# Attention stage of a fused MoE / linear-attention / MoE kernel: row statistics taken two batches ahead and rows loaded one step ahead

## The chip, the cores and the metric

The kernel runs on one core of one Trainium2 chip. The metric is device time in microseconds (us) of one launch, the median of three runs. The engines of the core work side by side, each on its own queue of instructions: TensorE (PE: matmuls and transposes), VectorE (DVE), ScalarE (ACT), GpSimd (POOL) and SyncE (SP, which issues most transfers). They are kept in step by semaphores.

## The reference

Input x is 8 batches of 512 rows of 256 floats. Three blocks follow one another, each on the layer-normed rows and added to them:

```python
x = x + 0.5 * ffn(layernorm(x), wg, w1, b1, w2, b2)          # top-1 gate, 8 experts
x = x + attn(layernorm(x), Wq, bq, Wk, bk, Wv, bv, Wo, bo, R)
x = x + 0.5 * ffn(layernorm(x), wg, w1, b1, w2, b2)

# ffn: each token goes to the expert of its largest gate, in order of the tokens,
# up to capacity 1.25 * 4096 / 8 = 640 an expert
h = relu(dispatched @ w1 + b1); expert_out = h @ w2 + b2       # 256 -> 1024 -> 256
y = gate * expert_out[slot of the token]                        # 0 where none was left

# attn: 16 heads of 16
f(t) = exp(t/4 @ R - 0.5 * sum((t/4)**2))                       # q' = f(q), k' = f(k)
kv = einsum('bhnd,bhne->bhde', k', v)
out = (q' @ kv) / (sum(q') + 1e-8);  return out @ Wo.T + bo
```

## The kernel before, in words

Five stages follow one another in each engine's program: the routing of the first block, its 8 experts, the attention over 8 batches with the routing of the third block in between, the 8 experts of the third block, the end. The change touches the attention stage alone.

A batch is 4 tiles of 128 rows. The attention stage is a pipeline of steps 0 to 9; the helper `steps` runs the first steps and the last as plain code and the ones between in a loop whose body holds two steps. In step n each engine works at three batches at once: batch n (called early: projections to q, k and v, feature map), batch n-1 (late: kv product, output, output projection, sum with the rows, and the statistics of the routing) and batch n-2 (placed: choice of the expert and of the slot). Each engine's order within a step is written out by hand in a function `attend`, and an engine takes its instructions strictly in that order.

What the prediction speaks of, in VectorE's `attend` of step n:

- `norm_stats` (L1237): 4 `bn_stats` (L1243, tile a_st) and 4 `bn_aggr` (L1248, a_mv) over x1, the rows of a batch, for the attention's layer norm. It waits for the load of these rows. In step n it stands at the very start and is for batch n+1.
- kv (L1278): the kv product of batch n-1 out of PSUM, times a mask; TensorE's output product (L933) waits for it. Then a_xT_lo (L1284), `route_choose` (L1063 to L1079), whose r_oh starts TensorE's `counts` (L821), and the projections of q and k queue on TensorE behind these.
- xb (L1323): rows plus output bias, the last reader of x1 of batch n. vt (L1328).
- `norm_shift` (L1255): the other half of the layer norm's statistics, for batch n+1; GpSimd's `norm_rstd` (L575, L579) comes between the two, and on GpSimd it stands behind the four indirect scatters of batch n-2 (L535). ScalarE's `norm` (L694) waits for it.
- L1341: the sum with the attention's output, for batch n-1. `route_stats` (L1031, L1041): 4 `bn_stats` and 4 `bn_aggr` over these new rows. GpSimd's `route_rstd` (L517, L519) follows, VectorE's `route_shift` (L1054) waits for it, and ScalarE's `route_norm` (L618) waits for that. Behind it ScalarE's queue holds kt (L744), the evacuation of the transposed rows (L629) and a_xT_hi (L714) of the next step; `route_low` (L1048, r_xT_lo) on VectorE waits for L629 and ends the step.

SyncE's part of the stage is `load_x1` (L436 to L442: the rows of a batch into one of two buffers, free when the batch two before has passed `norm` and xb) and `store_x2` (L444 to L447: the finished rows out, once L1341 has written them). The lines quoted are the order at SyncE and the end of VectorE's step:

```python
            def attention_traffic(n, h, r):
                load_x1(n, h, r)
                store_x2(n - 2, h - 1, r - 2)
```

Of the kernel before, what the change touches and what calls it, by code (L numbers as in the profile page):

```python
# [28 lines left out]
def macaron_kernel(nc, x, Wq, bq, Wk, bk, Wv, bv, Wo, bo, R, wg, w1, b1, w2, b2, out):  # L29
# [20 lines left out]
    with ExitStack() as ctx:  # L50
# [271 lines left out]
        def steps(eng, first, loop_from, loop_to, last, body):  # L322
            for n in range(first, loop_from):
                body(n, n // 2, n)
            with eng.Fori(0, (loop_to - loop_from) // 2) as i:
                for u in range(2):
                    body(loop_from + u + 2 * i, (loop_from + u) // 2 + i, loop_from + u)
            for n in range(loop_to, last):
                body(n, n // 2, n)
# [31 lines left out]
        def _(sp):  # L361
# [74 lines left out]
            def load_x1(n, h, r):  # L436
                if r >= 2:
                    sp.wait_ge(s_axn, NJ * (n - 1))
                    sp.wait_ge(s_xb, n - 1)
                sp.dma_start(x1[r % 2][:, :, :],  # L440
                             x1_rows[bass.ds(n * SEQ, SEQ), :].rearrange("(j p) d -> p j d", p=P)
                             ).then_inc(s_ax[r % 2], 16)  # L442
# [14 lines left out]
            load_weights(E + 1, E // 2, E + 1)  # L457

            def attention_traffic(n, h, r):
                load_x1(n, h, r)  # L460
                store_x2(n - 2, h - 1, r - 2)

            steps(sp, 2, 2, NBAT, NBAT, attention_traffic)
            store_x2(NBAT - 2, NBAT // 2 - 1, NBAT - 2)
            store_x2(NBAT - 1, NBAT // 2 - 1, NBAT - 1)

# [550 lines left out]
        def _(dve):  # L1017
# [33 lines left out]
            def route_shift(n, h, r):  # L1051
                x_at = route_rows(r)
                dve.wait_ge(s_rrs, n + 1)
                nc.vector.scalar_tensor_tensor(out=x_at[:, :, SHIFT:SHIFT + 1], in0=route_mv(r)[:, :, 0:1],  # L1054
                                               scalar=-1.0, in1=x_at[:, :, RSTD:RSTD + 1],
                                               op0=ALU.mult, op1=ALU.mult).then_inc(s_rsh, 1)
# [180 lines left out]
            def norm_stats(n, h, r):  # L1237
                if r >= 1:
                    dve.wait_ge(s_ax[r % 2], 16 * (h + r % 2))
                for j in range(NJ):  # L1240
                    if r == 0 and j % (NJ // 2) == 0:
                        dve.wait_ge(s_ax_first[j // (NJ // 2)], 16)
                    ins = nc.vector.bn_stats(a_st[:, j, :], x1[r % 2][:, j, :])  # L1243
                ins.then_inc(s_ast, 1)
                dve.wait_ge(s_ast, n + 1)
                dve.sem_inc(s_aggr_go, 1)
                for j in range(NJ):
                    ins = nc.vector.bn_aggr(a_mv[:, j, :], a_st[:, j, :])  # L1248
                ins.then_inc(s_avar, 1)
# [17 lines left out]
            def attend(n, h, r):  # L1267
                early, late, placed = r < NBAT, 1 <= r <= NBAT, r >= 2
                b, rb = n - 1, r - 1
                hb = h - 1 if r % 2 == 0 else h  # L1270
                hn = h if r % 2 == 0 else h + 1
                if r < NBAT - 1:
                    norm_stats(n + 1, hn, r + 1)
                if late:
                    dve.wait_ge(s_kvps, b + 1)
                    if rb >= 1:
                        dve.wait_ge(s_ops, b)
                    nc.vector.tensor_tensor(kv[:, :, 0:P], ps[:, 2, 0:D].rearrange("p (m e) -> p m e", e=P),  # L1278
                                            same_head[:, None, :].to_broadcast([P, KD, P]),
                                            ALU.mult).then_inc(s_kv, 1)  # L1280
                if early:
                    for k in range(KD):
                        dve.wait_ge(s_axhi, KD * n + k + 1)
                        nc.vector.tensor_tensor(a_xT_lo[:, k, :], ps[:, k, :], a_xT_hi[:, k, :],  # L1284
                                                ALU.subtract).then_inc(s_axlo, 1)
                if placed:
                    route_choose(NBAT + n - 2, h, NBAT + r - 2)
                    route_seen(NBAT + n - 2, h, NBAT + r - 2)
                if late:
                    def out_blocks(bank, blocks):  # L1290
                        return ps[:, bank, 0:blocks * (P + NH)].rearrange("p (g c) -> p g c", c=P + NH)

                    dve.wait_ge(s_ops, b + 1)
                    for bank, first, blocks in OUT_BANKS:
                        nc.vector.tensor_scalar(zt[:, first:first + blocks, :], out_blocks(bank, blocks)[:, :, P:P + NH],
                                                EPS_Z, None, ALU.add).then_inc(s_zt, 1)
                    dve.wait_ge(s_zt, len(OUT_BANKS) * (b + 1))
                    nc.vector.reciprocal(zr[:, :, :], zt[:, :, :]).then_inc(s_z, 1)
                    dve.wait_ge(s_z, b + 1)
                    if rb >= 1:  # L1300
                        dve.wait_ge(s_otp, b)
                    for bank, first, blocks in OUT_BANKS:
                        ins = nc.vector.tensor_tensor(
                            o_tok[:, first * P:(first + blocks) * P].rearrange("p (g a e) -> p g a e", g=blocks,
                                                                               e=HEAD_DIM),
                            out_blocks(bank, blocks)[:, :, 0:P].rearrange("p g (a e) -> p g a e", e=HEAD_DIM),
                            zr[:, first:first + blocks, :, None].to_broadcast([P, blocks, NH, HEAD_DIM]), ALU.mult)
                    ins.then_inc(s_o, 1)
                if placed:
                    route_place(NBAT + n - 2, h, NBAT + r - 2)  # L1310
                if early:
                    for i in range(3):
                        heads_low(n, r, i)
                if late:
                    for k in range(KD):
                        dve.wait_ge(s_ohi, KD * b + k + 1)
                        nc.vector.tensor_tensor(oT_lo[:, k, :], ps[:, k, :], oT_hi[:, k, :],
                                                ALU.subtract).then_inc(s_olo, 1)
                if early:
                    heads_low(n, r, 3)  # L1320
                    if r >= 2:
                        dve.wait_ge(s_x2, 2 * (n - 1))
                    nc.vector.tensor_tensor(xb[r % 2][:, :, :], x1[r % 2][:, :, :],  # L1323
                                            bo_sb[:, :, :].to_broadcast([P, NJ, D]), ALU.add).then_inc(s_xb, 1)
                    dve.wait_ge(s_vps, n + 1)
                    if r >= 2:
                        dve.wait_ge(s_kvps, n - 1)
                    nc.vector.scalar_tensor_tensor(out=vt[r % 2][:, :, :], in0=tok_banks(2), scalar=1.0 / W_SCALE,  # L1328
                                                   in1=bv_sb[:, :, :].to_broadcast([P, NJ, D]),
                                                   op0=ALU.mult, op1=ALU.add).then_inc(s_v, 1)  # L1330
                if r < NBAT - 1:
                    norm_shift(n + 1, hn, r + 1)
                if late:
                    dve.wait_ge(s_xb, b + 1)
                    if rb >= 2:
                        dve.wait_ge(s_rscat[rb % 2], 16 * NJ * hb)
                        dve.wait_ge(s_keep[rb % 2], 16 * hb)
                    for i in range(2):
                        at = slice(2 * i, 2 * i + 2)
                        dve.wait_ge(s_yps, 2 * b + i + 1)  # L1340
                        nc.vector.scalar_tensor_tensor(out=rows[rb % 2][:, at, 0:D], in0=tok_banks(0)[:, at, :],  # L1341
                                                       scalar=1.0 / W_SCALE, in1=xb[rb % 2][:, at, :],
                                                       op0=ALU.mult, op1=ALU.add).then_inc(s_x2, 1)
                    route_stats(NBAT + b, NBAT // 2 + hb, NBAT + rb)
                    route_shift(NBAT + b, NBAT // 2 + hb, NBAT + rb)
                    route_low(NBAT + b, NBAT // 2 + hb, NBAT + rb)

# [9 lines left out]
            nc.vector.memset(r_seen[0][:, 0, :], 0.0).then_inc(s_zero, 1)  # L1357
            norm_stats(0, 0, 0)
            norm_shift(0, 0, 0)
            steps(dve, 0, 3, NBAT - 1, NBAT + 2, attend)  # L1360
            for k in range(KD):
                w1_low(E, E // 2, E, k)
            slots_norm(E, E // 2, E)
# [29 lines left out]
```

## Time and profile before

| | |
|---|---|
| time, median of 3 runs (lowest, highest) | 807.42 us (806.85 to 808.51) |
| profiled execution: its own time, its span | 808.75 us, 806.7 us |
| mean granted TensorE clock | 0.981 |
| busy: PE, PEld, DVE, ACT, POOL | 719.5, 554.1, 515.6, 382.6, 271.6 us |
| attention stage, from about 320 to 556 us | clock 0.99; PE 220.9, DVE 152.8, ACT 117.3, POOL 54.5 us busy |
| transfers over the span | 88.24 MB, mean 109 GB/s |

The span is the time from the first to the last instruction on the core; the execution's own time holds about 2 us more around it. A busy share says little about what bounds: in the attention stage four engines hand tiles to one another several times in a step, so the waits and their order are to be read.

### The profile page before, as it was taken

Reading aid. Unit: us, or ns where it says so; the run is one execution under the profiler, and the core shown is the slowest. Engines: PE = TensorE matmul, PEld = TensorE weight load, DVE = VectorE, ACT = ScalarE, POOL = GpSimd, SP = SyncE. Lnnn points to the kernel's source line nnn. Section 1 sums busy time; section 2 is a strip of 40 time slices with the busy share of each in tenths; the row PEclk is TensorE's granted clock in tenths of the full one; section 3 lists DMA queues with packets and bytes.
Section 4 is the critical chain, followed back from the end, with each engine's and each line's share of the span. In section 5 each row is a group of like instructions: output and inputs, shape, how many; then the busy total and the mean of one; then the engine's idle time right before and its main releaser. Section 6 shows DMA issues by size and latency. Waiting matters only on the chain.

```text
span 806.7 us, 15934 instructions
## 1 busy us (share of the span) xinstructions
PE 719.5 (89%) x5903; PEld 554.1 (69%) x5903; DVE 515.6 (64%) x1176; ACT 382.6 (47%) x616; POOL 271.6 (34%) x245
## 2 busy tenths in 40 slices
PE   3457799999999999999999999986999999999993
PEld 3443587787787777577776777753687777778873
DVE  5890467767757762566668676754657766876751
ACT  4740446535733750545464546422734743654550
POOL 3377223442352342101233223224052343344242
PEclk9999799999999999999999999998999999999997
DMA  9982994342332101701220110112132432333000
GB/s 304 328 283 100 321 343 153 108 160 74 123 133 76 40 21 51 253 11 60 73 79 22 46 52 33 54 54 71 62 125 73 144 111 66 130 111 118 7 1 1
DMA packets 63659, 88.24 MB, mean 109 GB/s; under 512 B 5485, under 2 KB 56049, under 8 KB 63416
## 3 DMA queue, kind: packets, MB, share of 16 engines
q1 hardware_dynamic: 56696, 74.05, 28.0%
q0 software_dynamic: 6912, 13.51, 4.9%
q8 instruction: 33, 0.54, 0.3%
q14 instruction: 18, 0.15, 0.1%
HBM read 59.20 MB, written 38.04 MB: 121 GB/s over the span
## 4 chain that ended last, share of the span: by engine, by line
PE 54%; DVE 21%; issue 9%; POOL 6%; ACT 5%; DMA 2%; SPq 1%; DVEq 0%; POOLq 0%; ACTq 0%
PE ps L867 18%; PE ps L881 18%; PE ps L886 9%; PE ps L775 6%; POOL routed L535 3%; DVE w_lo L1182 3%; DVE xs L1167 2%; DVE r_st L1031 2%; DVE arena L1196 1%; ACT r_xn_both L618 1%; DVE rows L1341 1%; DVE a_st L1243 1%; POOL rows L519 1%; ACT r_xn_both L674 1%; DVE r_xT_lo L1048 1%
## 5 line engine op out<-in xcount | busy, mean ns | idle before, releaser
L674 ACT ACTIVATE arena<-ps,b_cols 128x640 f16<-128x640 f32 x128 | 101.7, 794 | 200.2 <-PE ps L867 120.1
L1196 DVE TENSOR_TENSOR arena<-r_xn_both,arena 128x640 f16<-128x640 f32 x128 | 124.0, 983 | 69.6 <-ACT r_xn_both L674 69.6
L867 PE MATMUL ps<-xT_hi,w_hi 128*128 128x320 f16 x512 | 112.1, 301 | 0.0
L867 PE MATMUL ps<-xT_lo,w_hi 128*128 128x320 f16 x512 | 111.9, 300 | 0.0
L867 PE MATMUL ps<-xT_hi,w_lo 128*128 128x320 f16 x512 | 111.5, 299 | 0.0
L674 ACT ACTIVATE r_xn_both<-ps,b_cols 128x640 f32<-128x640 f32 x128 | 101.1, 790 | 0.0
L881 PE MATMUL ps<-w_hi,arena 128*128 128x256 f16 x640 | 83.0, 273 | 15.5 <-DVE w_lo L1182 12.9
L560 POOL DMA_INDIRECT out_dram<-y_rows,y_idx x40 | 41.1, 1029 | 154.0 <-DVE y_rows L1211 130.8
L560 POOL DMA_INDIRECT x_rows<-y_rows,y_idx x40 | 41.0, 1025 | 153.9 <-DVE y_rows L1211 131.2
L550 POOL TENSOR_SCALAR w_hi<-w_sb 128x1024 f16<-128x1024 f32 x32 | 88.6, 2797 | 0.4
L1205 DVE SCALAR_TENSOR_TENSOR y_b<-ps,b_sb 128x256 f32<-128x256 f32 x80 | 34.0, 425 | 78.8 <-PE ps L886 78.8
L881 PE MATMUL ps<-w_lo,arena 128*128 128x256 f16 x640 | 83.0, 273 | 0.0
L886 PE MATMUL ps<-w_hi,arena 128*128 128x256 f16 x640 | 82.9, 273 | 0.0
L881 PEld LDWEIGHTS ps<-w_hi,arena 128*128 128x128 f16 x640 | 61.3, 98 | 26.3 <-issue 14.9
L535 POOL DMA_INDIRECT routed<-rows,r_idx x32 | 31.8, 993 | 113.2 <-DVE r_idx L1122 77.4
L881 PEld LDWEIGHTS ps<-w_lo,arena 128*128 128x128 f16 x640 | 62.6, 98 | 7.2
L886 PEld LDWEIGHTS ps<-w_hi,arena 128*128 128x128 f16 x640 | 62.6, 98 | 7.3
L867 PEld LDWEIGHTS ps<-xT_lo,w_hi 128*128 128x128 f16 x512 | 50.3, 98 | 19.7
L867 PEld LDWEIGHTS ps<-xT_hi,w_hi 128*128 128x128 f16 x512 | 50.3, 98 | 19.7 <-issue 1.1
L867 PEld LDWEIGHTS ps<-xT_hi,w_lo 128*128 128x128 f16 x512 | 50.2, 98 | 19.7
L782 PE MATMUL ps<-wT_hi 128*128 128x512 f16 x190 | 49.2, 422 | 5.8 <-POOLq L532 4.2
L1167 DVE TENSOR_SCALAR xs<-xe 128x256 f32<-128x256 f32 x80 | 29.5, 435 | 29.5 <-DMA xe<-routed 29.5
(166 smaller groups left out, 1320.8 us busy)
## 6 DMA issues: line engine op xcount, KB each, us to landing
w_sb<-in_L_ffn_w_dram SPq DMA_DIRECT2D x32, 1024.0 KB, 6.2
routed<-filler SPq DMA_DIRECT2D x2, 5200.0 KB, 29.2
xe<-routed SPq DMA_DIRECT2D x14, 650.0 KB, 4.2
rows_first<-in_L_attn_x_dram SPq DMA_DIRECT2D x8, 512.0 KB, 6.9
out_dram<-rows SPq DMA_DIRECT2D x8, 512.0 KB, 3.3
x<-x_rows SPq DMA_DIRECT2D x7, 512.0 KB, 4.4
b_sb<-in_L_ffn_b_dram SPq DMA_DIRECT2D x1, 1024.0 KB
xe<-routed SPq DMA_DIRECT2D x2, 390.0 KB, 3.5
```

The source lines that it names most:

```text
L535: pool.indirect_dma_start(routed[ph], bass.IndirectOffsetOnAxis(ap=route_idx(r)[:, j:j + 1], axis=0), route_rows(r)[:, j, :], None, bounds ...
L550: nc.gpsimd.tensor_scalar(w2_hi[:, i * FM // 2:(i + 1) * FM // 2, :], w2_sb[r % 2][:, i * FM // 2:(i + 1) * FM // 2, :], W_SCALE, None, AL ...
L560: pool.indirect_dma_start(after_ffn[ph], bass.IndirectOffsetOnAxis(ap=y_idx[r % 2][:, s:s + 1], axis=0), y_rows[r % 2][:, s, :], None, bou ...
L674: nc.scalar.activation(dst.rearrange("p (a t) -> p a t", a=2), ps[:, b:b + 2, 0:HALF], ACT.Relu, scale=H_SCALE / W_SCALE, bias=b1_cols[:, ...
L775: mm = nc.tensor.matmul(dst, stationary, moving, start=(i == 0), stop=(i == len(pairs) - 1))
L782: nc.tensor.matmul(ps[:, bank, :], wT_hi[:, 0, 0, 0:P], wT_hi[:, 0, :, :].rearrange("p k d -> p (k d)"), start=True, stop=True)
L867: mm = nc.tensor.matmul(ps[:, b + a, 0:HALF], w_part[:, k, m * P:(m + 1) * P], x_part[:, k, a * HALF:(a + 1) * HALF], start=(k == 0 and i ...
L881: nc.tensor.matmul(ps[:, b, 0:D], hT_hi[:, m, s * P:(s + 1) * P], w_part[:, m, :], start=(m == 0 and w_part is w2_hi), stop=False)
L886: mm = nc.tensor.matmul(ps[:, b, 0:D], hT_lo[:, m, s * P:(s + 1) * P], w2_hi[:, m, :], start=False, stop=(m == FM - 1))
L1167: nc.vector.tensor_scalar(xs[:, s, :], at[:, s, 0:D], at[:, s, RSTD:RSTD + 1], at[:, s, SHIFT:SHIFT + 1], ALU.mult, ALU.add).then_inc(s_xs, 1)
L1196: nc.vector.tensor_tensor(hT_lo[:, m, :], h_full[:, m % 2, :], hT_hi[:, m, :], ALU.subtract).then_inc(s_hlo, 1)
L1205: nc.vector.scalar_tensor_tensor(out=y_b[:, q, :], in0=ps[:, 4 + q, 0:D], scalar=1.0 / (H_SCALE * W_SCALE), in1=b2_sb[:, bass.ds(n - (r // ...
```

## The change

`norm_stats` for batch n+2 is taken at the end of step n, between `route_stats` and `route_shift`. Only `norm_stats(1)` stays at the start of step 0; no step after it begins with statistics. For this the rows are loaded earlier in SyncE's order: `load_x1(n + 1)` stands where `load_x1(n)` stood, ahead of the store that waits for L1341, and `load_x1(2)` is issued ahead of the loop. Since step numbers are compared with the last batches, VectorE's loop covers steps 3 and 4 only (before: 3 to 6) and SyncE's loop ends two steps earlier; the rest is plain code.

```diff
             def attention_traffic(n, h, r):
-                load_x1(n, h, r)
+                if r < NBAT - 1:
+                    load_x1(n + 1, h if r % 2 == 0 else h + 1, r + 1)
                 store_x2(n - 2, h - 1, r - 2)
 
-            steps(sp, 2, 2, NBAT, NBAT, attention_traffic)
+            load_x1(2, 1, 2)
+            steps(sp, 2, 2, NBAT - 2, NBAT, attention_traffic)
...
-                if r < NBAT - 1:
-                    norm_stats(n + 1, hn, r + 1)
+                if r == 0:
+                    norm_stats(1, 0, 1)
                 if late:
                     dve.wait_ge(s_kvps, b + 1)
...
                     route_stats(NBAT + b, NBAT // 2 + hb, NBAT + rb)
+                if r < NBAT - 2:
+                    norm_stats(n + 2, h + 1, r + 2)
+                if late:
                     route_shift(NBAT + b, NBAT // 2 + hb, NBAT + rb)
                     route_low(NBAT + b, NBAT // 2 + hb, NBAT + rb)
...
-            steps(dve, 0, 3, NBAT - 1, NBAT + 2, attend)
+            steps(dve, 0, 3, NBAT - 3, NBAT + 2, attend)
```

VectorE's queue at the end of step 1 and the start of step 2, before; a_st and a_mv are the attention's statistics, r_st and r_mv the routing's:

```order
383 L1031 BN_STATS r_st<-rows 128x6 x4
384 L1034 COPY rows<-ids 128x4
385 L1041 BN_AGGR r_mv<-r_st 128x2 x4
386 L1054 SCALAR_TENSOR_TENSOR rows<-r_mv,rows 128x4
387 L1048 TENSOR_TENSOR r_xT_lo<-ps,r_xT_hi 128x512 x2
388 L1243 BN_STATS a_st<-x_1 128x6 x4
389 L1248 BN_AGGR a_mv<-a_st 128x2 x4
390 L1278 TENSOR_TENSOR kv<-ps,same_head 128x2x128
391 L1284 TENSOR_TENSOR a_xT_lo<-ps,a_xT_hi 128x512 x2
```

The same place in the changed kernel (its lines have moved down by two):

```order
383 L1033 BN_STATS r_st<-rows 128x6 x4
384 L1036 COPY rows<-ids 128x4
385 L1043 BN_AGGR r_mv<-r_st 128x2 x4
386 L1245 BN_STATS a_st<-x_1 128x6 x4
387 L1250 BN_AGGR a_mv<-a_st 128x2 x4
388 L1056 SCALAR_TENSOR_TENSOR rows<-r_mv,rows 128x4
389 L1050 TENSOR_TENSOR r_xT_lo<-ps,r_xT_hi 128x512 x2
390 L1280 TENSOR_TENSOR kv<-ps,same_head 128x2x128
391 L1286 TENSOR_TENSOR a_xT_lo<-ps,a_xT_hi 128x512 x2
```

The eight statistics instructions have moved from between `route_low` and kv to a place ahead of `route_shift`. The other queue that changes is SyncE's, at the start of its attention loop, as a difference:

```order
+L440 DMA x1_0<-x1_rows 128x4x256
 L325 UNCONDITIONAL_BRANCH
 L325 ISA
 L440 ISA
-L440 DMA x1_0<-x1_rows 128x4x256
-L445 REGISTER_ALU
+L440 DMA x1_1<-x1_rows 128x4x256
+L445 ISA
 L446 ISA
 L446 DMA out_0_dram<-rows0 128x4x256
```

The load of batch 2 stands ahead of the loop, and the load of batch 3 stands ahead of the store of batch 0, where it stood behind it.

## Rows read from the trace of the kernel before

**Rows 1.** Windows, one step each: us, busy (x) by engine, PEclk, DMA share, GB/s

```profile
449.20:475.60 26.40, 25.33 (x221) 19.62 (x220) 18.75 (x57) 14.41 (x28) 7.25 (x8) 1.00 0.13 40
...
502.00:526.40 24.40, 23.89 (x210) 18.32 (x209) 16.84 (x48) 12.35 (x24) 5.20 (x6) 1.00 0.13 45
```

**Rows 2.** Chain of waits, end of step 5: start us, us, what

```profile
471.86 0.18 DVE rows L1054
...
475.01 0.58 ACT r_xT_hi L629
...
476.81 1.41 DVE a_st L1243 x4
```

**Rows 3.** Timeline of DVE, start of step 5: start us, us, instruction [idle before]

```profile
449.19 1.29 DVE L1048 TENSOR_TENSOR r_xT_lo<-ps,r_xT_hi 128x512 f16<-128x512 f32 x2 [3.57 <-ACT r_xT_hi L629]
450.40 1.39 DVE L1243 BATCH_NORM_STATS2 a_st<-x 128x6 f32<-128x256 f32 x4
451.94 0.38 DVE L1248 BATCH_NORM_AGGREGATE a_mv<-a_st 128x2 f32<-128x6 f32 x4 [0.15 <-DVE a_st L1243]
452.24 0.41 DVE L1278 TENSOR_TENSOR kv<-ps,same_head 128x256 f32<-128x256 f32 x1
```

**Rows 4.** Timeline of DVE, end of step 6 and start of step 7

```profile
493.45 0.16 DVE L1255 SCALAR_TENSOR_TENSOR a_rs<-a_mv,a_rs 128x4 f32<-128x4 f32 x1 [0.26 <-POOL a_rs L579]
...
498.22 0.17 DVE L1054 SCALAR_TENSOR_TENSOR rows<-r_mv,rows 128x4 f32<-128x4 f32 x1 [1.40 <-POOL rows L519]
501.96 1.29 DVE L1048 TENSOR_TENSOR r_xT_lo<-ps,r_xT_hi 128x512 f16<-128x512 f32 x2 [3.57 <-ACT r_xT_hi L629]
503.77 0.42 DVE L1278 TENSOR_TENSOR kv<-ps,same_head 128x256 f32<-128x256 f32 x1 [0.52 <-PE ps L775]
```

**Rows 5.** Timeline of PE, first matmul of counts in steps 5, 6, 7

```profile
455.18 0.18 PE L821 MATMUL ps<-r_oh,upto 128*128 128x32 bf16 x1 [0.35 <-DVE r_oh L1079]
...
481.30 0.19 PE L821 MATMUL ps<-r_oh,upto 128*128 128x32 bf16 x1
...
506.44 0.19 PE L821 MATMUL ps<-r_oh,upto 128*128 128x32 bf16 x1
```

**Rows 6.** Timeline of DVE, end of step 5

```profile
464.76 1.22 DVE L1323 TENSOR_TENSOR rows_first<-x,bo_sb 128x1024 f32<-128x1024 f32 x1
...
470.09 0.38 DVE L1041 BATCH_NORM_AGGREGATE r_mv<-r_st 128x2 f32<-128x6 f32 x4
471.86 0.17 DVE L1054 SCALAR_TENSOR_TENSOR rows<-r_mv,rows 128x4 f32<-128x4 f32 x1 [1.40 <-POOL rows L519]
475.61 1.29 DVE L1048 TENSOR_TENSOR r_xT_lo<-ps,r_xT_hi 128x512 f16<-128x512 f32 x2 [3.58 <-ACT r_xT_hi L629]
```

**Rows 7.** Timeline of DVE, routing of the first block

```profile
17.29 1.40 DVE L1031 BATCH_NORM_STATS2 r_st<-rows_first 128x6 f32<-128x256 f32 x4
...
19.14 0.13 DVE L1054 SCALAR_TENSOR_TENSOR rows_first<-mv_first,rows_first 128x4 f32<-128x4 f32 x1
```

**Rows 8.** Timeline of POOL, first routing and step 5

```profile
17.69 1.01 POOL L519 TENSOR_TENSOR rows_first<-mv_first,exponent 128x4 f32<-128x4 f32 x1
...
465.01 1.87 POOL L579 TENSOR_TENSOR a_rs<-a_mv,exponent 128x4 f32<-128x4 f32 x1 [0.16 <-POOL a_mv L575]
```

**Rows 9.** Timeline of SP, loads of batches 2 and 3

```profile
340.25 0.39 SPq L440 DMA_DIRECT2D x<-x_rows  x1
...
364.49 1.08 SPq L440 DMA_DIRECT2D x<-x_rows  x1
```

**Rows 10.** Timeline of DVE, step 0, start and end of step 1

```profile
338.37 1.21 DVE L1323 TENSOR_TENSOR rows_first<-x,bo_sb 128x1024 f32<-128x1024 f32 x1
...
344.11 1.41 DVE L1243 BATCH_NORM_STATS2 a_st<-x 128x6 f32<-128x256 f32 x4 [3.32 <-DMA x<-x_rows]
...
359.95 1.22 DVE L1323 TENSOR_TENSOR rows_first<-x,bo_sb 128x1024 f32<-128x1024 f32 x1
...
365.04 0.38 DVE L1041 BATCH_NORM_AGGREGATE r_mv<-r_st 128x2 f32<-128x6 f32 x4
```

**Rows 11.** Line L440, all seven loads, issue to landing

```profile
DMA to landing us min/median/max: 3.7/4.4/5.1
```

## The prediction

> **What bounds the kernel now.** I read the chain of waits over two steps of the attention stage first, then each engine's timeline over the same stretch, then the windows by step. In the windows [rows 1] the reader is to see that a middle step takes 26.40 us, that TensorE is busy for 25.33 of them at a granted clock of 1.00 (2.4 GHz), and that step 7, the only full step of the old kernel that begins without statistics, takes 24.40. The chain of waits [rows 2] runs at the end of a step through VectorE's route_shift (L1054), then ScalarE's queue behind it down to the evacuation L629, VectorE's L1048, and then the attention's statistics L1243. So L1243 is on the path, in front of kv. The timeline of VectorE [rows 3] gives its price there: from L1243 at 450.40 to kv at 452.24 are 1.84 us in which TensorE's output product cannot start. And VectorE sits idle for 1.40 us each time in front of L1054, waiting for GpSimd's power [rows 6]. The statistics go from the first place into that hole.
>
> **What the removal at the start of a step is worth.** Not 1.84 us: the kv product itself has to be ready. Step 7 shows the shape without statistics: L1048 at 501.96, kv at 503.77, with 0.52 idle until TensorE's product has come [rows 4]. That is 1.81 us after L1048 against 3.05 in step 5 (449.19 to 452.24, [rows 3]), 1.24 less. What counts is the point where TensorE goes on, the first matmul of counts, since the q and k projections queue right behind it. From L1048 to it are 5.69 us in step 6 (475.61 to 481.30), 4.48 in step 7 (501.96 to 506.44) and 5.99 in step 5 (449.19 to 455.18) [rows 4 to 6]. Steps 2 and 4 read like 6, step 3 like 5. I take the smaller difference, 5.69 - 4.48 = 1.21 us: the other 0.30 of steps 3 and 5 comes with the loops of engines that the change doesn't touch. If it went too, those two steps would give 1.51 each.
>
> Which steps gain: before, statistics stood at the start of steps 0 to 6. Step 0 keeps them. At the start of step 1 they were for batch 2 and waited for its load; now they are the last thing of step 0, which is the same place in VectorE's queue with the same load in front of them, so nothing changes. Steps 2 to 6 gain: 5 x 1.21 = 6.05 us. In some steps norm_shift waits for GpSimd, 0.26 us in step 6 [rows 4]; that chain hangs on the slots chosen in the same step and moves earlier with it, so it takes nothing back.
>
> **What the insertion at the end of a step costs.** Ends of steps 1 to 5 get the eight instructions (step 0 has no route_shift, step 6 gets none). In step 5, bn_aggr of the routing begins at 470.09 [rows 6]. The instruction behind such a group of four starts 0.30 us after the group (451.94 to 452.24, [rows 3]), so the statistics could start at 470.39. From the start of such a group to a route_shift behind it are 1.85 us in the first routing stage (17.29 to 19.14, [rows 7]), where the code has this very order. So route_shift would start at 472.24 in place of 471.86: 0.38 us later. Behind it everything to L1048 is ScalarE's own queue without a gap (3.75 us from L1054 to L1048 in step 5, 3.74 in step 6 [rows 4, 6]), so the step's end moves by 0.38 in full: 5 x 0.38 = 1.90 us.
>
> **The load.** This is a new wait in front of route_shift: VectorE stands at the statistics until the rows of batch n+2 have landed, and route_shift, ScalarE's route_norm, kt, both evacuations, and TensorE's transposes and kv product all queue behind it. The buffer comes free with xb (L1323). Step 0 shows the whole way: xb starts at 338.37, SyncE issues at 340.25, statistics start at 344.11, 5.74 us after the start of xb, with the issue 3.8 us ahead of landing [rows 9, 10]. In step 5 the slot opens at 470.39, 5.63 after xb (464.76): 0.11 short [rows 6]. In step 1 it opens at 365.04 + 0.30 = 365.34, 5.39 after xb (359.95): 0.35 short [rows 10]. All five pairs, of which these are the last and the first, leave 0.35, 0.17, 0.12, 0 and 0.11: 0.75 us. One issue more: the load of batch 3 took 1.08 us at SyncE where the others take 0.38 or 0.39 [rows 9]. It was the first pass through the second half of SyncE's loop, and the changed kernel still has such a pass, now with VectorE waiting: 0.70 us. In the old kernel all of this was covered, because the load had the whole of ScalarE's stretch in front of it.
>
> The range of landing times in the trace is 3.7 to 5.1, median 4.4 [rows 11]. All but that of step 0 were issued right behind a store; now the load is issued ahead of it and about 2 us before. I take 3.8, from the one load that ran without a store ahead. Lower end 3.7, upper end 5.1, of which 0.70 is the long issue.
>
> By the Trainium skill (DMA: Bandwidth & Descriptors, section on the anatomy of one DMA) a transfer costs some 2.0 us plus its bytes over 436 GB/s; for 512 KB that is, as an estimate, 3.2 us. The trace disagrees, with 3.7 us for the fastest load [rows 11]. By that rule no load would be late and the sum would be 1.45 us better, about 803.3.
>
> **Code.** VectorE's program has more plain code and a shorter loop. I count nothing; what it could cost once is of the size of that 0.70 us issue, and it could as well give back a little of the 0.30 of steps 3 and 5.
>
> **Sum.** -6.05 + 1.90 + 0.75 + 0.70 = -2.70 us. The profiled execution took 808.75 us (span 806.7), so the changed kernel would take 806.05 in its place; the median of the runs is 1.33 lower, 807.42, which gives 804.7. What comes after the attention only starts earlier.
>
> **Rivals.**
>
> 1. *The load is late and sits in front of route_shift (slower).* For it: the slot opens 0.1 to 0.35 us before even the fast landing, so every further 0.1 us of landing costs 0.5 us in five steps. Against: there is no store just ahead of it any more. At the median landing of 4.4, 0.6 more than in step 0, the sum is -2.70 + 2.85 (step 4 has 0.15 to spare) = +0.15, 807.6. That is the point from which it decides; with all at 5.1 it is +6.35 - 2.70 - 0.70 (the long issue is in the 5.1) = +2.95, 810.4. Indirect scatters of GpSimd are in flight at about the same time, which could push it there.
>
> 2. *GpSimd's power is slowed by VectorE.* Until now VectorE was idle while L519 ran. L579 took 1.87 us in step 5 with xb running beside it, against 1.01 for L519 [rows 8]. If the statistics did the same to L519, route_shift would wait 0.86 longer than now in place of 0.38: 5 x 0.48 = 2.4 us more, -0.3, 807.1. Against: in the first routing stage L519 ran beside bn_stats of the next batch in 1.01 us (17.69, [rows 7, 8]). The Trainium skill (SBUF — State Buffer, section on who interferes with whom) lets GpSimd be locked out by VectorE's instructions with two SBUF inputs, as xb is; bn_stats has one. By that rule, the trace agrees.
>
> 3. *TensorE becomes the bound.* It is idle for only 26.40 - 25.33 = 1.07 us of a step [rows 1]. If its own stream let no more than that go, the gain would be 5 x 1.07 = 5.35 and the sum -2.0, 805.4. Against: step 7 has the same work for early, late and placed batches on TensorE and got down to 24.40, 23.89 busy.
>
> 4. *Loads in time, and the 0.30 of steps 3 and 5 goes too*: -6.65 + 1.90 = -4.75, 802.7; half of it 803.7.
>
> **How the numbers follow.** Forecast 0.48 (804.7, own range 803.8 to 805.7). Rival 4 0.12, rival 3 0.08 (on the bound, half faster and half the same), rival 2 0.08, rival 1 at about the median landing 0.11 and beyond it, slower, 0.13. A measurement of this kernel tells about 0.2%, 1.6 us, from no change: faster is below 805.8, slower above 809.0. Faster 0.48 + 0.12 + 0.04 = 0.64, same 0.04 + 0.08 + 0.11 = 0.23, slower 0.13. The range 803.0 to 807.7 reaches from most of rival 4 to the load at its median landing and leaves out the late loads.
>
> **What would show it.** In the profile after: from L1050 (the old L1048) to the first matmul of counts about 4.5 us in steps 2 to 6, with kv waiting for TensorE as in step 7. A wait of the statistics for the load of 0 to 0.4 us at the ends of steps 1 to 5, one of them near 1. L519's successor at 1.01 us. The old L1054 without idle before it, 2.15 to 2.5 us after the start of bn_aggr in place of 1.77. Middle steps near 25.7 us (26.4 - 1.21 + 0.38 and the wait). I am wrong if the load lands 4.4 us or more after its issue, if GpSimd's power takes longer, or if counts start no earlier than 5.2 us after the old L1048.

## The result

The changed kernel takes 801.09 us (median of 4 runs, 799.65 to 801.97) beside 807.13 us for the kernel before: 6.0 us less, ratio 0.9921 with a 95% interval of 0.9901 to 0.9942. Later, beside other kernels, it was timed again at 0.9916 (0.9900 to 0.9932). The forecast had the direction and the mechanism but not the size: 2.7 us less, 804.7, range 803.0 to 807.7. The measured time lies below the range.

The page of the profile after:

```profile
span 799.2 us, 15852 instructions
PE 718.5 (90%) x5903; PEld 553.3 (69%) x5903; DVE 515.4 (64%) x1176; ACT 382.9 (48%) x616; POOL 271.8 (34%) x245
```

The busy times are those of before within 1.0 us. Little but waiting has gone. The profiled execution took 801.24 us; its span is 7.5 us below the old one, of which 0.7 lie ahead of the attention and 1.2 behind it. Neither belongs to the change. From the last pair of VectorE's L1048 to the end of the span it is 259.8 us in this trace of the kernel before and 258.6 in that of the changed kernel; the experiments below take one or the other too, and the one that moves only the loads, which gains nothing, has 258.6. So I measure the stage inside the traces: from the start of xb in step 0 to the last pair of L1048 (L1050 after; step 8), 208.55 us before and 202.92 after. That is 5.63 us, and it is what has to be explained.

VectorE's timeline at the end of step 2 and the start of step 3; [rows 3, 6] show the start and the end of step 5 before:

```profile
389.34 0.38 DVE L1043 BATCH_NORM_AGGREGATE r_mv<-r_st 128x2 f32<-128x6 f32 x4
389.64 1.37 DVE L1245 BATCH_NORM_STATS2 a_st<-x 128x6 f32<-128x256 f32 x4
391.15 0.38 DVE L1250 BATCH_NORM_AGGREGATE a_mv<-a_st 128x2 f32<-128x6 f32 x4
391.45 0.13 DVE L1056 SCALAR_TENSOR_TENSOR rows<-r_mv,rows 128x4 f32<-128x4 f32 x1
395.16 1.29 DVE L1050 TENSOR_TENSOR r_xT_lo<-ps,r_xT_hi 128x512 f16<-128x512 f32 x2 [3.58 <-ACT r_xT_hi L631]
396.99 0.42 DVE L1280 TENSOR_TENSOR kv<-ps,same_head 128x256 f32<-128x256 f32 x1 [0.54 <-PE ps L777]
```

The statistics start 0.30 us after the routing's bn_aggr, with no wait for the load. route_shift follows 2.11 us after bn_aggr in place of 1.77, and kv comes 1.83 us after L1050 and waits for TensorE, as it did in step 7 before [rows 4].

The first matmul of counts, from TensorE's timeline of steps 2 and 3:

```profile
374.66 0.19 PE L823 MATMUL ps<-r_oh,upto 128*128 128x32 bf16 x1
...
399.85 0.18 PE L823 MATMUL ps<-r_oh,upto 128*128 128x32 bf16 x1 [0.16 <-issue]
```

That is 4.40 and 4.69 us after L1050 (370.26, 395.16). Steps 4 to 6 have 4.40, 4.95 and 4.39; before, the five had 5.69, 5.99, 5.69, 5.98 and 5.69. This is the sign that the prediction named, about 4.5.

The windows of steps 2 to 6, from L1050 to L1050 (us, busy (x) by engine, PEclk, DMA share, GB/s):

```profile
370.26:395.16 24.90, 24.85 (x217) 18.95 (x216) 18.61 (x57) 14.39 (x28) 7.35 (x8) 1.00 0.18 64
395.16:420.43 25.27, 25.01 (x219) 19.29 (x218) 18.67 (x57) 14.39 (x28) 7.26 (x8) 1.00 0.19 64
420.43:445.66 25.23, 24.97 (x215) 18.77 (x214) 18.70 (x58) 14.30 (x28) 7.34 (x8) 1.00 0.17 54
445.66:471.10 25.44, 25.23 (x221) 19.55 (x220) 18.60 (x58) 14.42 (x28) 7.23 (x8) 1.00 0.13 41
471.10:496.02 24.92, 24.86 (x217) 19.06 (x216) 17.14 (x49) 14.29 (x28) 7.33 (x8) 1.00 0.08 27
```

Before, these steps took 25.88, 26.40, 26.35, 26.42 and 26.35 us. TensorE, idle for 1.07 us of the step in [rows 1], is now idle for 0.05 to 0.26. Step 1 has become longer, by 0.39 us, since it gains nothing and pays for the statistics at its end; step 8 is 0.39 shorter, which the second experiment explains.

The loads, from SyncE's timeline at the ends of steps 0 and 1, and VectorE's instructions around them:

```profile
338.99 0.37 SPq L440 DMA_DIRECT2D x<-x_rows  x1
...
360.75 0.39 SPq L440 DMA_DIRECT2D x<-x_rows  x1
```

```profile
337.68 1.22 DVE L1325 TENSOR_TENSOR rows_first<-x,bo_sb 128x1024 f32<-128x1024 f32 x1
...
359.28 1.22 DVE L1325 TENSOR_TENSOR rows_first<-x,bo_sb 128x1024 f32<-128x1024 f32 x1
...
364.36 0.38 DVE L1043 BATCH_NORM_AGGREGATE r_mv<-r_st 128x2 f32<-128x6 f32 x4
364.70 1.40 DVE L1245 BATCH_NORM_STATS2 a_st<-x 128x6 f32<-128x256 f32 x4
```

xb ends at 338.90 and the load is issued at 338.99; it ends at 360.50 and the next is issued at 360.75. In [rows 9, 10] the way from the end of xb (339.58) to the issue (340.25) had taken 0.67 us. This is the term that failed: the forecast took the whole way of step 0 for each step.

### The profile page after: what moved, and what is told of

It reads as the page before. It is cut to its first block, busy times and chain, and to the rows that moved or that the text cites. A ratio compares the mean times of both kernels' runs of the same rounds, so it can differ in the third digit from the quotient of the medians.

```text
span 799.2 us, 15852 instructions
## 1 busy us (share of the span) xinstructions
PE 718.5 (90%) x5903; PEld 553.3 (69%) x5903; DVE 515.4 (64%) x1176; ACT 382.9 (48%) x616; POOL 271.8 (34%) x245
## 4 chain that ended last, share of the span: by engine, by line
PE 57%; DVE 20%; issue 8%; POOL 5%; ACT 5%; DMA 2%; SPq 0%; POOLq 0%; DVEq 0%; ACTq 0%
PE ps L869 18%; PE ps L883 18%; PE ps L888 9%; PE ps L777 7%; POOL routed L537 3%; DVE w_lo L1184 3%; DVE xs L1169 2%; DVE r_st L1033 2%; ACT r_xn_both L620 2%; DVE arena L1198 1%; PE ps L935 1%; DVE rows L1343 1%; DVE a_st L1245 1%; ACT r_xn_both L676 1%; PE ps L913 1%
```

## The experiments

The theory (A): each step's gain is the statistics taken out from in front of kv, less the delay they put on route_shift; the load comes in time because SyncE issues it quicker than in step 0 of the kernel before. "Stage" below is the stretch defined above.

**Loads alone.** VectorE's order as before, SyncE's as after:

```diff
-                load_x1(n, h, r)
+                if r < NBAT - 1:
+                    load_x1(n + 1, h if r % 2 == 0 else h + 1, r + 1)
                 store_x2(n - 2, h - 1, r - 2)
...
-            steps(sp, 2, 2, NBAT, NBAT, attention_traffic)
+            load_x1(2, 1, 2)
+            steps(sp, 2, 2, NBAT - 2, NBAT, attention_traffic)
```

> Only SyncE's part of the change: rows of batch n+1 are loaded ahead of the store, VectorE's order is the old one. Theory A (the gain is the 1.2 to 1.4 us of statistics in front of kv; the early load only makes room for it): no change, within 0.7 us of the kernel before, the steps 2 to 6 stay at 25.9 to 26.4 us. Rival B (part of the gain comes from loads and stores that collide less): 1 us or more faster. In its trace the load of batch 2 should be issued about 0.1 us after the end of xb, where it was 0.67, because it no longer is the first wait of SyncE's loop.

Measured: ratio 0.9999 (0.9988 to 1.0010), stage 208.63 us, so nothing. SyncE issues the load of batch 2 at

```profile
337.88 0.37 SPq L440 DMA_DIRECT2D x<-x_rows  x1
```

and xb ends at 337.79: 0.09 us. So the 0.67 goes when this load stands in plain code ahead of the loop. That it had been the first wait of SyncE's loop, the reason given in the expectation, is not the whole of it: the load of batch 3 is the first thing in the loop here and in the changed kernel, and it goes out 0.25 us after its xb. What made the 0.67 stays open. It cost the kernel before nothing, since kv waited for TensorE there anyway, for 2.2 us. The early load only makes room; rival B falls.

**Loop alone.** The kernel before with VectorE's loop cut:

```diff
-            steps(dve, 0, 3, NBAT - 1, NBAT + 2, attend)
+            steps(dve, 0, 3, NBAT - 3, NBAT + 2, attend)
```

> The kernel before with VectorE's loop cut to steps 3 and 4, no instruction moved. Theory A: the loop is worth little; at most the 0.48 us in which VectorE waited for nothing ahead of bn_aggr in step 8 goes, and up to 0.1 us a step in steps 5 and 6: 0 to 0.7 us faster. Rival C (the part of the gain beyond the forecast comes from plain code instead of the loop): 1.5 us or more faster.

Measured: ratio 0.9988 (0.9979 to 0.9996), stage 207.93 us, 0.62 less. Step 8 takes 20.12 us in place of 20.49: bn_aggr in it had waited 0.48 us for nothing that the profile shows,

```profile
541.68 0.38 DVE L1041 BATCH_NORM_AGGREGATE r_mv<-r_st 128x2 f32<-128x6 f32 x4 [0.48 <-issue]
```

in the kernel before, and starts without a gap here. Steps 4 and 6 are 0.14 and 0.12 shorter. So the loop is a small part of the gain, which the forecast put at nothing; rival C falls. Why the wait and the 0.1 us go with the loop, no run shows.

**Statistics left out.** The changed kernel without the `bn_stats` and `bn_aggr` of batches 2 to 7; their waits and signals stay, so that the attention of these batches is computed with old statistics:

```diff
                 for j in range(NJ):
...
-                    ins = nc.vector.bn_stats(a_st[:, j, :], x1[r % 2][:, j, :])
+                    if r < 2:
+                        ins = nc.vector.bn_stats(a_st[:, j, :], x1[r % 2][:, j, :])
+                if r >= 2:
+                    dve.sem_inc(s_avar, 1)
+                    return
```

> The changed kernel with the eight statistics instructions of batches 2 to 7 left out (the waits stay). It shows what the insertion still costs. Theory A: route_shift starts 1.77 us after the start of bn_aggr again in place of 2.1 to 2.2, in five steps, 1.6 us less than the changed kernel, so 7.2 to 8 us less than the kernel before. Rival D (in the hole they cost nothing): the time of the changed kernel, 6 us less than before.

Measured: ratio 0.9914 (0.9897 to 0.9931), stage 201.65 us, 1.27 less than the changed kernel's. route_shift is back at 1.78 us after bn_aggr. The total time (801.42) doesn't show the 1.27, it is the number of rival D; the runs of the two kernels overlap, and the stretch in the trace is the better measure here. By it the statistics still cost something in the hole, but theory A's 1.6 was not reached. Item 4 of the account below comes back to this.

**Statistics behind route_shift.** One place later, in the time in which VectorE waits for ScalarE's L629 [rows 3]:

```diff
+                    route_shift(NBAT + b, NBAT // 2 + hb, NBAT + rb)
                 if r < NBAT - 2:
                     norm_stats(n + 2, h + 1, r + 2)
                 if late:
-                    route_shift(NBAT + b, NBAT // 2 + hb, NBAT + rb)
                     route_low(NBAT + b, NBAT // 2 + hb, NBAT + rb)
```

> The changed kernel with the statistics one place later, behind route_shift and ahead of route_low, where VectorE waits 3.57 us for ScalarE and the eight instructions need 1.84. Theory A: they cost nothing there, the same as leaving them out: 1.6 us less than the changed kernel, 7.2 to 8 us less than the kernel before, route_shift 1.77 us after the start of bn_aggr, r_xT_lo about 3.75 after route_shift. Rival E (VectorE's statistics slow ScalarE or the waits behind, or r_xT_lo comes late): no better than the changed kernel.

Measured: 799.67 us, ratio 0.9902 (0.9886 to 0.9919), stage 201.62 us, the same as without the statistics. VectorE's timeline, end of step 2:

```profile
390.77 0.17 DVE L1056 SCALAR_TENSOR_TENSOR rows<-r_mv,rows 128x4 f32<-128x4 f32 x1 [1.40 <-POOL rows L521]
390.86 1.40 DVE L1245 BATCH_NORM_STATS2 a_st<-x 128x6 f32<-128x256 f32 x4
392.40 0.38 DVE L1250 BATCH_NORM_AGGREGATE a_mv<-a_st 128x2 f32<-128x6 f32 x4
394.52 1.29 DVE L1050 TENSOR_TENSOR r_xT_lo<-ps,r_xT_hi 128x512 f16<-128x512 f32 x2 [1.74 <-ACT r_xT_hi L631]
```

There is still 1.74 us of waiting behind them: in the larger hole they are free, as expected. Rival E falls.

**The load behind the store.** The changed kernel with the two lines of SyncE's step exchanged:

```diff
+                store_x2(n - 2, h - 1, r - 2)
                 if r < NBAT - 1:
                     load_x1(n + 1, h if r % 2 == 0 else h + 1, r + 1)
-                store_x2(n - 2, h - 1, r - 2)
```

> The changed kernel with SyncE's load put back behind the store of each step. The load is then issued about 0.7 us after the store, some 3 us later than now, and cannot land before 3 to 3.5 us after the place in VectorE's queue where the statistics stand. Theory A (a late load in front of route_shift costs its lateness in full, in five steps, step 1's end among them): VectorE idle about 3 us ahead of the statistics in four or five steps, 12 to 16 us more than the changed kernel, 813 to 818. Rival F (the pipeline has slack for it behind route_shift): under 5 us more.

Measured: 826.24 us, ratio 1.0236 (1.0217 to 1.0254), 25 us more than the changed kernel where 12 to 16 were expected. VectorE waits, at the end of step 3:

```profile
428.17 1.41 DVE L1245 BATCH_NORM_STATS2 a_st<-x 128x6 f32<-128x256 f32 x4 [3.51 <-DMA x<-x_rows]
```

The five such waits are 4.23, 3.22, 3.51, 3.46 and 3.39 us, together 17.8 of the 25.8 us by which the stage has grown (228.70). The rest is TensorE's clock. The windows of steps 2 to 6 of this kernel:

```profile
373.90:403.00 29.10, 26.12 (x217) 19.88 (x216) 18.73 (x57) 14.46 (x28) 7.35 (x8) 0.97 0.16 55
403.00:433.70 30.70, 27.04 (x217) 20.84 (x216) 18.98 (x57) 14.38 (x28) 7.53 (x8) 0.94 0.17 53
433.70:464.20 30.50, 26.89 (x216) 20.49 (x215) 18.85 (x58) 14.44 (x28) 7.32 (x8) 0.95 0.14 45
464.20:494.60 30.40, 27.23 (x220) 21.02 (x219) 18.69 (x57) 14.43 (x28) 7.23 (x8) 0.95 0.12 35
494.60:521.20 26.60, 26.55 (x220) 20.73 (x219) 17.17 (x50) 14.43 (x28) 7.33 (x8) 0.95 0.07 25
```

The granted clock, 1.00 in every step of the changed kernel, is 0.94 to 0.97. TensorE's timeline, end of step 2:

```profile
400.23 2.06 PE L796 MATMUL ps<-ident,r_xn_both 128*128 128x128 f32 x8 [2.88 <-ACT r_xn_both L620]
402.08 1.92 PE L913 MATMUL ps<-ident,a_xn 128*128 128x128 f32 x8
```

It stood idle for 2.88 us behind the late route_shift. The eight transposes of L913 then took 1.92 us, against 1.09 in the changed kernel. Windows ahead of the place, in it and behind it (columns as before) show the granted clock fall to 0.50, the lower of TensorE's two levels (1.2 and 2.4 GHz), and come back:

```profile
398.00:401.60 3.60, 1.28 (x6) 0.60 (x6) 1.30 (x8) 2.11 (x5) 0.00 (x0) 1.00 0.00 0
401.80:405.00 3.20, 3.20 (x16) 3.15 (x16) 1.29 (x2) 2.57 (x6) 0.00 (x0) 0.50 0.02 5
405.20:408.00 2.80, 2.80 (x51) 2.79 (x50) 1.60 (x4) 0.00 (x0) 0.00 (x0) 1.00 0.00 0
```

A stretch like this one, of a little over 3 us at 0.50, stands behind each of TensorE's five waits for L620, which are 2.86 to 3.70 us long. At half the clock it loses some 1.6 us of work in each. That is an estimate, 8 us in five, and as much as is left of the 25.8. So a late load costs its lateness in full, and TensorE's clock on top.

**xb behind vt, statistics ahead of route_shift.** In the changed kernel xb and vt are exchanged on VectorE:

```diff
-                    nc.vector.tensor_tensor(xb[r % 2][:, :, :], x1[r % 2][:, :, :],
-                                            bo_sb[:, :, :].to_broadcast([P, NJ, D]), ALU.add).then_inc(s_xb, 1)
                     dve.wait_ge(s_vps, n + 1)
...
                                                    op0=ALU.mult, op1=ALU.add).then_inc(s_v, 1)
+                    nc.vector.tensor_tensor(xb[r % 2][:, :, :], x1[r % 2][:, :, :],
+                                            bo_sb[:, :, :].to_broadcast([P, NJ, D]), ALU.add).then_inc(s_xb, 1)
```

> The changed kernel with xb and vt exchanged in VectorE's queue, so that the buffer of the rows comes free 1.13 us later. The loads landed 0.04 to 0.6 us ahead of the statistics' place, so they now come 0.5 to 1.1 us late. Theory A (this is the point from which rival 1 of the prediction decides): 0.5 to 1.1 us in each of five steps, 4 us more than the changed kernel, about 805. Rival G (vt earlier gives some of it back, or the loads adapt): under 1 us more.

Measured: 806.76 us, ratio 0.9997 (0.9986 to 1.0008); the stage starts at xb, which has moved, and can't be compared here. The whole gain has gone for 1.13 us of buffer time. From the old place of the statistics (bn_aggr's start plus 0.30) they are now 1.67, 0.99, 1.26, 1.03 and 1.05 us late, at the end of step 2 for example:

```profile
390.73 1.41 DVE L1245 BATCH_NORM_STATS2 a_st<-x 128x6 f32<-128x256 f32 x4 [0.91 <-DMA x<-x_rows]
```

That is 6.0 us. It is a little more than expected: in the first case, 1.67, the load was issued at 360.52 and the statistics started at 364.97, 4.4 us later, where the loads of batches 2 to 7 in the changed kernel took 3.7 to 3.9. The same load takes 4.8 and 4.9 us in the other two runs of this order of xb; why, stays open.

**The same exchange, statistics behind route_shift.**

> The same exchange of xb and vt, with the statistics behind route_shift. There they have 3.57 us of waiting for ScalarE and need 1.84, so 1.7 us of lateness should be free. Theory A: no loss against the kernel with the statistics behind route_shift, 799 to 800.5. Rival G: vt earlier changes the step by itself, in the same amount as in the run before.

Measured: 798.28 us, ratio 0.9892 (0.9875 to 0.9908). No loss, and a little less than the 799 to 800.5 expected; the statistics wait for a load only once, for 0.36 us. Steps 2 to 6 take 24.43, 24.87, 24.58, 25.13 and 24.58 us, 1.25 less together than with xb first.

The traces show where the 1.25 comes from. With xb first it runs beside one of GpSimd's two instructions of norm_rstd in each step, and that one takes longer: in the changed kernel a_mv (L577) 1.13 us in three of the five steps, and a_rs (L581) 1.84 and 1.85 in the other two. With vt in its place both are short in all five, as in step 3:

```profile
410.44 0.22 POOL L577 TENSOR_TENSOR a_mv<-a_mv,eps 128x4 f32<-128x4 f32 x1
410.83 1.04 POOL L581 TENSOR_TENSOR a_rs<-a_mv,exponent 128x4 f32<-128x4 f32 x1 [0.17 <-POOL a_mv L577]
```

norm_shift waits for them, and L1343 stands behind it. L1343 starts 0.17, 0.36, 0.35, 0 and 0.34 us earlier after L1050 than with xb first, and the steps are 0.16, 0.37, 0.35, 0.01 and 0.35 us shorter.

The chain of waits, from 424 to 450 us:

```profile
by line: PE ps L777 75.6%; PE ps L935 12.0%; PE ps L913 4.2%; PE ps L796 3.8%; PE ps L964 3.4%; PE ps L823 0.6%; issue 0.6%; PE ps L827 0.3%; PE ps L824 0.1%
```

It lies wholly on TensorE. That does not yet make TensorE the bound: it is idle for 0 to 0.16 us a step here and for 0 to 0.22 with xb first, and the end of the step still comes 8.3 us after the start of L1343, as in the kernel before. Two ways, TensorE's and the one over VectorE and ScalarE, end almost together.

**Load behind the store, statistics behind route_shift.**

> The load behind the store, as in the kernel before, and the statistics behind route_shift. The load lands about 3 to 3.5 us after the old place of the statistics, 1.2 to 1.8 us after the new one; 1.73 is free there. Theory A: 0 to 0.5 us more than without this, 799.5 to 801.5, so that the order of loads and stores hardly matters once the statistics stand behind route_shift. Rival F2: the lateness costs in full, 806 or more.

Measured: 799.57 us, ratio 0.9908 (0.9887 to 0.9929), stage 201.69 us. The statistics wait for the load for 1.7 to 2.4 us in five steps, end of step 2:

```profile
391.37 0.17 DVE L1056 SCALAR_TENSOR_TENSOR rows<-r_mv,rows 128x4 f32<-128x4 f32 x1 [1.40 <-POOL rows L521]
393.42 1.41 DVE L1245 BATCH_NORM_STATS2 a_st<-x 128x6 f32<-128x256 f32 x4 [1.88 <-DMA x<-x_rows]
...
395.26 1.26 DVE L1050 TENSOR_TENSOR r_xT_lo<-ps,r_xT_hi 128x512 f16<-128x512 f32 x2
```

and it costs nothing: route_shift has gone out first. TensorE waits for nothing longer than 0.3 us in steps 2 to 6, and its granted clock is 1.00 in each. The same load that cost 25 us ahead of route_shift is free behind it.

**Three kernels side by side.** The changed kernel:

> The changed kernel once more, beside the next two. Theory A: 0.992 of the kernel before, 6 us less, with the attention stage 5.6 us shorter in its trace and what lies outside the stage unchanged but for scatter.

800.93 us, ratio 0.9916 (0.9900 to 0.9932), stage 203.15 us. The statistics behind route_shift:

> The statistics behind route_shift once more, beside the changed kernel on the same chip. Theory A: 1.3 us less than the changed kernel, about 799.7. Rival D: no difference that can be measured.

800.18 us, ratio 0.9910 (0.9894 to 0.9925), stage 201.28 us, 1.87 less than the kernel beside it. The ratios overlap, so the total times don't prove this kernel better than the changed one; the stage does in both pairs, by 1.3 and 1.9 us. With vt ahead of xb as well:

> The same with vt ahead of xb, once more. From its first trace: steps 2 to 6 are 1.25 us shorter together than with xb first, so 2.5 us less than the changed kernel, 798.5. Rival: the first trace was scatter and it equals the run before.

797.91 us (797.84 to 798.93), ratio 0.9885 (0.9869 to 0.9901): 3.0 us below the changed kernel by the medians, and the best of all that ran. The intervals of the two just touch (0.9900, 0.9901). From L1050 in step 1 to L1050 in step 8 it takes 168.14 us, against 170.57 for the changed kernel and 169.08 for the one between. So the exchange of xb and vt gives 0.9 us this time, where the first pair had 1.25; the 0.3 between them is step 3, of which item 4 below tells.

## Why the prediction was too small

The direction, the place and the mechanism came out as forecast: steps 2 to 6 gain at their start, step 1 does not, kv waits for TensorE, route_shift is delayed by a third of a us, GpSimd is not slowed. Five terms were off. Stage, in us:

| term | forecast | runs | from |
|---|---|---|---|
| statistics gone ahead of kv, 5 steps | -6.05 | -6.3 (-6.6) | statistics behind route_shift against before, less the loop |
| route_shift later, 5 steps | +1.90 | +1.3 (+1.9) | changed kernel against statistics behind route_shift |
| waits for the load | +0.75 | 0 | changed kernel |
| one long issue | +0.70 | 0 | changed kernel |
| VectorE's loop | 0 | -0.6 | loop alone |
| sum | -2.70 | -5.6 | |

In brackets the second pair, whose changed kernel had a stage of 203.15 and so a sum of -5.4. The rows of the middle column are differences of the same few stages and must add up to the measured gain; the sum is no evidence by itself. What the runs show are the single rows.

1. *The load (1.45 of the 2.9 us missing) is the step that failed.* The prediction took 5.74 us from the start of xb to the statistics from step 0 and called every slot 0 to 0.35 us short. The landing time was right: 3.8 forecast, 3.7 to 3.9 measured. Wrong was the stretch ahead of it. It contained 0.67 us from the end of xb to the issue, which the row of SyncE showed by itself, and which in the changed kernel is 0.07 to 0.09 in plain code and 0.24 to 0.25 in the loop. The 0.42 that this is less covers the largest of the shortfalls, 0.35. All loads landed in time, in step 1 with nothing to spare (issue at 360.75, 3.9 us, statistics at 364.70, 0.34 after bn_aggr in place of 0.30). I had looked at the sum of a way and not at its parts, one of which this place had alone. The 3.2 us that the prediction worked out by the Trainium skill (DMA: Bandwidth & Descriptors, section on the anatomy of one DMA, whose fit is for transfers issued by GpSimd) is not why they were in time: none of these loads in the changed kernel landed in less than 3.7 us.

2. *The long issue.* The prediction carried 1.08 us over because the loop still had that pass. The kernel with the load behind the store shows it again at the same place,

```profile
363.24 1.06 SPq L440 DMA_DIRECT2D x<-x_rows  x1
```

0.78 us after the store's issue, and the one with the statistics behind route_shift as well has 0.91. With the load ahead of the store and some 2 us away from it, it is gone. The changed kernel has 0.39 there. The later passes had 0.38 or 0.39 at the same distance behind a store, so the first pass belongs to it too; why, stays open.

3. *The gain per step* was taken at its lower end, 1.21. Summed over steps 2 to 6, without the loop, it is 6.3 to 6.6 us, 1.26 to 1.33 a step, inside the bounds given (1.21 and 1.51). It did not come about as rival 4 had it, though: the 0.30 by which counts came later in steps 3 and 5 did not go, it is 0.29 and 0.55 now. Counts moved up by 1.29 or 1.30 us in four steps and by 1.03 in step 5. Step 7, from which the 1.21 was read, keeps its 4.48, where steps 2, 4 and 6 come down to 4.40.

4. *The delay of route_shift* is 0.42 us in step 1 and 0.33 in four steps, 1.74 together; 1.90 was forecast. Some 0.3 of it reaches the end of each step. That the first pair shows only 0.03 in step 3 and the second 0.61 has another cause. Step 3 takes one of two lengths in the runs of one and the same kernel (24.92 and 25.24 with the statistics behind route_shift, 25.27 and 25.53 in the changed kernel), and GpSimd's timeline tells which: a_mv starts just ahead of xb, and in the long case it takes 1.31 us, in the short one 0.22 or 0.23. With the statistics behind route_shift, first and second run:

```profile
408.73 1.31 POOL L577 TENSOR_TENSOR a_mv<-a_mv,eps 128x4 f32<-128x4 f32 x1
```

```profile
407.78 0.22 POOL L577 TENSOR_TENSOR a_mv<-a_mv,eps 128x4 f32<-128x4 f32 x1
```

xb starts at 408.76 and at 407.81. L1343 then comes 0.3 us later in the long case. Long compared with long and short with short, the statistics cost 0.38 us in step 1 and 0.3 in each of the other four, about 1.6, between the 1.3 and the 1.9 of the table and below the 1.90 of the forecast.

5. *The loop* was put at nothing. It gave 0.6, over half of it the 0.48 us wait of one instruction.

The rivals: the late load (1) did not happen, but it was well priced in its slope and badly in its end. The forecast's own terms put the point where nothing is left at 0.8 us of lateness a step (6.05 - 1.90 over five steps); it is 1.2 (6.0 over five). That was measured with xb and vt exchanged, which gives something back by itself, so 1.2 is an upper bound. With 3.5 us it costs 25 us and not the lateness alone, since TensorE's clock was not in the sum. The 5.1 us at the upper end of the landing times was also that of the load of batch 1, which has no store ahead of it, so the prediction's split by stores was not clean. GpSimd slowed by statistics (2) did not happen: next to bn_stats its power (L521) took what it took before [rows 8], while beside xb the other one (L581) is still long, on GpSimd's timeline of steps 1 and 3

```profile
365.10 1.01 POOL L521 TENSOR_TENSOR rows<-r_mv,exponent 128x4 f32<-128x4 f32 x1
...
409.77 1.85 POOL L581 TENSOR_TENSOR a_rs<-a_mv,exponent 128x4 f32<-128x4 f32 x1 [0.17 <-POOL a_mv L577]
```

By the rule of the Trainium skill (SBUF — State Buffer, section on who interferes with whom) only xb of the two, with two SBUF inputs, holds GpSimd off, and the trace agrees. TensorE as the bound (3) did not limit this change to its 1.07 us a step, as step 7 had told: its busy time in the step of [rows 1] fell from 25.33 to 25.23 us as well. Rival 4 was the nearest, at 0.12. Of its two conditions the loads came in time, and the 0.30 of steps 3 and 5 stayed; so its price of 802.7 is near for a reason that is half luck.

The range was too narrow on its good side. It ended at 803.0 with "most of rival 4". All loads in time and the gain at its own upper bound of 6.65, less the 1.90, give 802.7, already outside; the 0.6 of the loop and the 0.3 by which route_shift's delay was less take that to about 801.8, and the stage's 5.63 taken from 807.42 is the same 801.8. Of the last 0.7 down to the median of 801.09, 0.3 is the kernel before itself (807.13 beside it); the other 0.4 is no more than the scatter of the runs.

## What to carry to other kernels

Work moved into a wait is free only in a hole longer than itself, and on the side where nobody waits for what stands behind it: the same eight instructions cost about 1.6 us in five steps ahead of route_shift and nothing behind it. With a load in front of them the side matters more: 3.5 us of lateness cost 25 us ahead of the signal that others wait for and nothing behind it. And a latency read from one place is to be split into wait, issue and landing before it is carried to another.

## What had not been expected of the hardware

- SyncE issued a load 0.07 to 0.09 us after its semaphore in plain code and 0.24 to 0.25 in a loop, but 0.67 at the first load in the loop of the kernel before, while the first load in the changed kernel's loop took 0.25.
- A load issued 0.75 to 0.78 us behind a store, in the first pass of that half of the loop, took 0.91 to 1.16 us to issue, in four kernels; at all other places it took 0.37 to 0.46.
- Behind each of five waits of TensorE of 2.86 to 3.70 us the granted clock was 0.50 for a little over 3 us, and 0.94 to 0.97 over steps 2 to 6 in place of 1.00. With idle stretches of up to 1.02 us in steps 2 to 7 of the kernel before, the clock stayed at 1.00.
- GpSimd's small addition (a_mv, 0.22 us alone) took 1.13 to 1.31 us when it ran into xb on VectorE, and 0.22 when it got ahead of it. Which of the two happened in step 3 changed the step by 0.3 us.
